# An LSTM and attention kernel: group preparation moved among the last LSTM steps, shifts moved, mask and maximum fused per head

### What does this kernel compute?

```python
def reference(x, adj, Wg0, bg0, Wg1, bg1, Wih, Whh, bih, bhh, W):   # x [64, 128, 128]
    h = relu(einsum('ts,bsh->bth', adj, x @ Wg0 + bg0))
    h = relu(einsum('ts,bsh->bth', adj, h @ Wg1 + bg1))
    for p in range(1, 5):                    # windows of p rows, one LSTM of p steps over each
        nw = 128 // p
        wins = h[:, :nw * p, :].reshape(B * nw, p, H)
        last = lstm_last(Wih[p-1], Whh[p-1], bih[p-1], bhh[p-1], wins)   # gates i, f, g, o
        h = h.at[:, arange(nw) * p + (p - 1), :].set(last.reshape(B, nw, H))
    x = layernorm(x + h)
    q, k, v = split_heads(x @ W)             # 4 heads of 32
    scores = q @ k.T / sqrt(32) + where(adj == 0, -inf, 0)
    return layernorm(x + softmax(scores) @ v)
```

### Which lines change?

- The head's slots have a table for each engine. On PE and ACT, k of the first group comes ahead of q and v; k and q are made after step 6 and v after step 7, with q of the first group in another bank. POOL does slots 8 to 10 after step 5 and 11 to 13 after step 6; DVE does slots 11 and 12 inside the last step, between its cell and its state.
- Shifts stand at the end of DVE's slot, behind the mask; that of the first norm one slot earlier.
- Mask and maximum: q is negated, a masked score gets +3e38, and one tensor_tensor_reduce for each head adds the mask and takes the least; the exponential has a scale of -1.
- The last graph: its y is made on DVE, and its power, shift, normalization and store are its own; the three graphs before it are normalized on ACT and stored by a transfer of their own.

```diff
+    MASKED = 3e38
     GB = 4
...
 
-        SLOTS_AFTER = {0: [0, 1, 2], 2: [3], 3: [4, 5, 6], 4: [7], 5: [8], 6: [9, 10], 7: [11]}
-        PE_SLOTS_AFTER = {0: [0, 1, 2], 2: [3], 3: [4, 5, 6], 4: [7], 5: [8], 6: [9], 7: [10, 11]}
...
+
+        PE_SLOTS_AFTER = {2: [3], 4: [7], 5: [8], 6: [9, 10], 7: [11]}
+        ACT_SLOTS_AFTER = {5: [8], 6: [9, 10], 7: [11]}
+        DVE_SLOTS_AFTER = {2: [3], 3: [4, 5], 4: [6, 7], 5: [8, 9], 6: [10]}
+        POOL_SLOTS_AFTER = {0: [0], 2: [4], 3: [6], 4: [7], 5: [8, 9, 10], 6: [11, 12, 13]}
+
+        def lstm_phase(engine, lstm_step, attention_slot, slots_after):
...
                 for t in graph_at(n, 4):
+                    if t == B - 1:
+                        break
                     g, slot = t // GB, t % GB
                     pool.wait_ge(attended_made, seen(t + 1))
...
                     nc.gpsimd.tensor_tensor(x1t_lo[:], x1_t, x1t_hi[:].bitcast(F32), ALU.subtract).then_inc(x1t_lo_made, 1)
+                for g in group_at(n, 20):
+                    if g == NG - 1:
+                        inverse_deviation(1, g, slice(0, GB - 1))
                 for g in group_at(n, 21):
-                    inverse_deviation(1, g)
+                    if g == NG - 1:
+                        inverse_deviation(1, g, slice(GB - 1, GB), 1)
+                    else:
+                        inverse_deviation(1, g)
...
                 for g in group_at(n, 22):
-                    pool.wait_ge(shift_made[1], seen(g + 1))
-                    pool.wait_ge(stored[g % 3], seen(16 * (g // 3)))
-                    alone(pool)
-                    if g == NG - 1:
-                        normalize(1, g, out_tile[:, g % 3], y[:, g % 3], range(3, GB)).then_inc(out_made, 1)
-                    else:
+                    if g < NG - 1:
+                        pool.wait_ge(shift_made[1], seen(g + 1))
+                        pool.wait_ge(stored[g % 3], seen(16 * (g // 3)))
+                        alone(pool)
                         normalize(1, g, out_tile[:, g % 3], y[:, g % 3], range(2))
...
-            lstm_phase(pool, lstm_step, attention_slot)
-            for n in range(HEAD, SLOTS):
+            lstm_phase(pool, lstm_step, attention_slot, POOL_SLOTS_AFTER)
+            for n in range(HEAD + 2, SLOTS):
                 attention_slot(n)
...
                     for h in range(HEADS):
                         last = nc.scalar.activation(by_head(prob[:, m])[:, h], by_head(masked[:, m])[:, h],
-                                                    ACT.Exp, bias=neg_max[:, m, h:h + 1])
+                                                    ACT.Exp, bias=least[:, m, h:h + 1],
+                                                    scale=-1.0)
...
-                for g in group_at(n, 9):
+                for g in group_at(n, 9 if n >= HEAD else 11):
...
-                for g in group_at(n, 10):
+                for g in group_at(n, 10 if n >= HEAD else 9):
...
-                for g in group_at(n, 11):
+                for g in group_at(n, 11 if n >= HEAD else 10):
                     act.wait_ge(q_made, seen(g + 1))
-                    nc.scalar.activation(q_t[:, g % 2], bank[:, KQV], ACT.Copy, scale=HD ** -0.5).then_inc(q_out, 1)
+                    nc.scalar.activation(q_t[:, g % 2], bank[:, queries_at(g)], ACT.Copy, scale=-HD ** -0.5).then_inc(q_out, 1)
...
-            lstm_phase(act, lstm_step, attention_slot)
+            lstm_phase(act, lstm_step, attention_slot, ACT_SLOTS_AFTER)
             for n in range(HEAD, SLOTS):
                 attention_slot(n)
+            act.wait_ge(shift_made[1], seen(NG))
+            act.wait_ge(stored[(NG - 1) % 3], seen(16 * ((NG - 1) // 3)))
+            for b in range(GB - 1):
+                last = nc.scalar.activation(out_tile[:, (NG - 1) % 3, of(b)], y[:, (NG - 1) % 3, of(b)], ACT.Identity,
+                                            bias=shift[:, 1, (NG - 1) % 2, b:b + 1], scale=rstd[:, 1, (NG - 1) % 2, b:b + 1])
+            last.then_inc(last_three_out, 1)
...
                 cell_of(s)
                 if s.first and s.stream == 0 and step_before(s, pair):
                     state_of(step_before(s, pair))
+                if s.done == ALL_STEPS:
+                    attention_slot(HEAD - 1)
+                    attention_slot(HEAD)
                 if not (s.last and s.stream == 1) or s.p == SKIPS and pair.number == 1:
...
                         dve.wait_ge(resid_made, seen(g + 1))
                     stats_of(0, g, b, resid[:, g % 2])
-                for g in group_at(n, 7):
-                    shift_of(0, g)
-                for g in group_at(n, 22):
-                    shift_of(1, g)
                 for t in graph_at(n, 4):
                     dve.wait_ge(rec_made, seen(t + 1))
...
                                             weighed[:, :, 0:HD],
                                             rec[:, t % 2].rearrange("p (h o) -> p h o", o=1).broadcast_to([128, HEADS, HD]),
                                             ALU.mult).then_inc(attended_made, 1)
+                    if t == B - 1:
+                        dve.wait_ge(attended_made, seen(B))
+                        nc.vector.tensor_tensor(y[:, t // GB % 3, of(t % GB)], attended[:, t % 2], x1[:, t // GB % 4, of(t % GB)],
+                                                ALU.add).then_inc(y_made, 1)
                 for t in graph_at(n, 0):
                     dve.wait_ge(scores_made, seen(t + 1))
                     dve.wait_ge(prob_made, seen(t - 1))
-                    nc.vector.tensor_tensor(by_head(masked[:, t % 2]), bank[:, SCORES:SCORES + HEADS, 0:T],
-                                            rows_of(mask[:], HEADS), ALU.add).then_inc(masked_made, 1)
+                    for h in range(HEADS):
+                        last = nc.vector.tensor_tensor_reduce(by_head(masked[:, t % 2])[:, h], bank[:, SCORES + h, 0:T], mask[:],
+                                                              1.0, 3.4e38, ALU.add, ALU.min, least[:, t % 2, h:h + 1])
+                    last.then_inc(max_made, 1)
                 for t in graph_at(n, 5):
                     moments_of(1, t // GB, t % GB)
                 for g, b in resid_graphs:
                     moments_of(0, g, b)
-                for t in graph_at(n, 0):
-                    dve.wait_ge(masked_made, seen(t + 1))
-                    nc.vector.tensor_reduce(neg_max[:, t % 2], by_head(masked[:, t % 2]), AX_X, ALU.max,
-                                            negate=True).then_inc(max_made, 1)
+                for g in group_at(n, 22):
+                    if g < NG - 1:
+                        shift_of(1, g)
+                for g in group_at(n, 20):
+                    if g == NG - 1:
+                        shift_of(1, g, slice(0, GB - 1))
+                for g in group_at(n, 6):
+                    shift_of(0, g)
                 for g in group_at(n, 3):
                     dve.wait_ge(ht_made, seen(g + 1))
                     dve.wait_ge(res_in, 16 * (g + 1))
...
                         dve.wait_ge(x1_made, seen(g - 1))
                     nc.vector.scalar_tensor_tensor(resid[:, g % 2], bank[:, TRANSPOSES], 0.5, x_res,
                                                    ALU.mult, ALU.add).then_inc(resid_made, 1)
-                for g in group_at(n, 22):
+                for g in group_at(n, 21):
                     if g == NG - 1:
-                        dve.wait_ge(shift_made[1], seen(g + 1))
-
+                        shift_of(1, g, slice(GB - 1, GB), 1)
+                        dve.wait_ge(shift_made[1], seen(NG + 1))
                         dve.wait_ge(stored[g % 3], seen(16 * (g // 3)))
-                        for b in range(3):
-                            last = nc.vector.tensor_scalar(out_tile[:, g % 3, of(b)], y[:, g % 3, of(b)], rstd[:, 1, g % 2, b:b + 1],
-                                                           shift[:, 1, g % 2, b:b + 1], ALU.mult, ALU.add)
-                        last.then_inc(last_out, 1)
-
-            lstm_phase(dve, lstm_step, attention_slot)
-            for n in range(HEAD, SLOTS):
+                        nc.vector.tensor_scalar(out_tile[:, g % 3, of(GB - 1)], y[:, g % 3, of(GB - 1)],
+                                                rstd[:, 1, g % 2, GB - 1:GB], shift[:, 1, g % 2, GB - 1:GB],
+                                                ALU.mult, ALU.add).then_inc(last_out, 1)
+
+            lstm_phase(dve, lstm_step, attention_slot, DVE_SLOTS_AFTER)
+            for n in range(HEAD + 1, SLOTS):
                 attention_slot(n)
         @block.tensor
...
                         pe.wait_ge(gate_active[GATE_O], seen(ALL_STEPS))
-                    pe.wait_ge(masked_made, seen(t))
+                    pe.wait_ge(max_made, seen(t))
                     for h in range(HEADS):
                         last = nc.tensor.matmul(bank[:, SCORES + h, 0:T], q_t[of(h, HD), g % 2, of(slot)],
```

(73 more changed lines are left out.)

### What did one profiled run look like?

How to read it: one execution, slowest core, us unless ns; L and a number is a source line. 1 busy time by engine, 2 the same in 40 slices (tenths; PEclk the granted TensorE clock), 3 DMA queues, 4 the chain that set the end, 5 groups by cost and what they waited for, 6 DMA issues and landing times. The chain is left out here.

```text
span 527.3 us, 10165 instructions
## 1 busy us (share of the span) xinstructions
PE 488.7 (93%) x3268; PEld 417.2 (79%) x3268; DVE 385.9 (73%) x914; ACT 367.8 (70%) x780; POOL 287.4 (55%) x390
## 2 busy tenths in 40 slices
PE   5999999799999899999999989499999999999993
PEld 4888888677777898899777767379888888888883
DVE  1578778867887766776766785558788887888883
ACT  1678877776755675666656645379888888888982
POOL 1256666742233323332322444556998899998865
PEclk9999999999999899999999999779999999999997
DMA  5511110000000000000000000000111221111101
GB/s 153 168 47 55 41 40 1 2 21 1 0 1 0 1 2 2 0 2 0 1 0 2 0 22 20 20 21 23 41 42 42 62 61 42 42 41 42 41 23 60
DMA packets 29957, 15.60 MB, mean 30 GB/s; under 512 B 945, under 2 KB 29905, under 8 KB 29905
## 3 DMA queue, kind: packets, MB, share of 16 engines
q1 hardware_dynamic: 29408, 14.62, 9.4%
q10 hardware_dynamic: 496, 0.34, 0.3%
HBM read 10.76 MB, written 4.19 MB: 28 GB/s over the span
## 5 line engine op out<-in xcount | busy, mean ns | idle before, releaser
L569 ACT ACTIVATE late<-bank,gate_bias 128x512 f32<-128x512 f32 (+1 forms) x252 | 144.7, 638 | 38.6 <-PE bank L925 34.5
L466 POOL TENSOR_TENSOR seq_lo<-late,seq_hi 128x512 fp32r<-128x512 f32 (+1 forms) x36 | 44.7, 1241 | 107.5 <-DVE seq_hi L729 102.1
L871 PE MATMUL bank<-seq_lo,wih_hi 128*128 128x512 f32 (+1 forms) x252 | 93.2, 370 | 4.0 <-POOL seq_lo L485 4.0
L866 PE MATMUL bank<-seq_hi,wih_hi 128*128 128x512 f32 (+1 forms) x252 | 94.8, 376 | 0.0
L867 PE MATMUL bank<-seq_hi,wih_lo 128*128 128x512 f32 (+1 forms) x252 | 93.0, 369 | 0.0
L628 ACT ACTIVATE late<-late,neg_max 128x128 f32<-128x128 f32 x256 | 81.5, 395 | 11.2 <-DVE neg_max L829 11.1
L466 POOL TENSOR_TENSOR state_lo<-late,state_hi 128x512 fp32r<-128x512 f32 (+1 forms) x36 | 43.5, 1208 | 75.4 <-DVE state_hi L729 74.1
L575 ACT ACTIVATE late<-late 128x512 f32<-128x512 f32 (+1 forms) x72 | 41.9, 582 | 57.6 <-DVE late L715 31.5
L724 DVE SCALAR_TENSOR_TENSOR late<-late 128x512 f32<-128x512 f32 (+1 forms) x72 | 53.0, 736 | 32.0 <-ACT late L575 24.8
L711 DVE SCALAR_TENSOR_TENSOR late<-late 128x512 f32<-128x512 f32 (+1 forms) x72 | 58.5, 812 | 16.7 <-ACT late L569 16.0
L1038 PEld LDWEIGHTS bank<-early,late 128*128 128x128 f32 x512 | 62.5, 192 | 10.2 <-ACT late L635 8.1
(11 more groups left out here) (93 smaller groups left out, 988.3 us busy)
## 6 DMA issues: line engine op xcount, KB each, us to landing
early<-in_x SPq DMA_DIRECT2D x32, 256.0 KB, 2.6
out_x<-late SPq DMA_DIRECT2D x16, 256.0 KB, 2.2
early<-in_L_gnn_Wih SPq DMA_DIRECT2D x1, 768.0 KB, 4.9
early<-in_L_gnn_Whh SPq DMA_DIRECT2D x1, 768.0 KB, 6.6
early<-in_L_gnn_Wih SPq DMA_DIRECT2D x1, 256.0 KB, 3.0
wqkv<-in_L_gnn_W ACTq DMA_DIRECT2D x1, 192.0 KB, 4.8
w<-in_L_gnn_Wg ACTq DMA_DIRECT2D x1, 64.0 KB, 2.4
adj_nat<-in_adj SPq DMA_DIRECT2D x1, 64.0 KB, 2.2
```

The source lines that it names most:

```text
L466: nc.gpsimd.tensor_tensor(lo, shaped(state[:, s.stream], s.p), hi.bitcast(F32), ALU.subtract).then_inc(state_lo_made, 1)
L569: nc.scalar.activation(gates[:, s.stream, gate, 0:COLS[s.p]], bank[:, gates_at(s, pair) + gate, 0:COLS[s.p]], ACT.Tanh, bias=gate_bias[:, ...
L866: nc.tensor.matmul(dst, hi, x_hi, start=start, stop=False)
L871: return nc.tensor.matmul(dst, hi, x_lo, start=False, stop=stop)
```

### How fast was the old version?

| | before |
|---|---|
| median of 3 runs | 528.5 us (527.36 to 529.53) |
| profiled execution, its own time | 528.99 us |
| its span in the trace | 527.3 us |
| PE busy | 488.7 us (93%) |
| PE weight loads (PEld) busy | 417.2 us (79%) |
| DVE busy | 385.9 us (73%) |
| ACT busy | 367.8 us (70%) |
| POOL busy | 287.4 us (55%) |
| mean granted TensorE clock | 0.978 |

### What did the forecast say?

No engine was taken as saturated: short waits couple them, and PE and POOL stop a group near 10.5 us. Attention 7.5, seam 4.5 and tail 1 sum to 13: 528.5 - 13 = 515.5 us, 508 to 525 in 8 of 10.

### What happened to the run time?

The edit saved 1.5% of the run time.

| | before | after |
|---|---|---|
| median of 5 runs | 528.5 us (527.36 to 529.76) | 521.04 us (519.39 to 523.06) |
| ratio after / before | | 0.9847, 95% interval 0.9809 to 0.9885 |
| profiled execution, its own time | 528.99 us | 523.06 us |
| its span in the trace | 527.3 us | 521.3 us |
| PE / PEld busy | 488.7 / 417.2 us | 490.1 / 422.3 us |

A forecast was written before the change was run, and what follows sets the result against it.

The forecast's parts named there:

- Steady attention: Groups of four graphs, about 11.0 us each, shorten to near 10.5: about 0.5 us times 15 groups, 7.5 us.
- PE would stop the group near 10.5: Steady attention: VectorE gets up to 1.9 us a group, but PE and POOL, about 10 us of work each, limit it.
- Moved behind the product, the shift should find its power done.: VectorE's queue in steady attention: the 1.11 us wait a group for GpSimd's power should go.
- The fusion of mask and maximum: VectorE, each graph: four 128-column operations, about 1.15 us, replace mask 0.68 and maximum 0.69, saving 0.2 us.
- The forecast way to a slower kernel: Fused operations cost 0.5 us each; VectorE limits groups at about 11.7 us, kernel near 533; slower by over 0.5%: 0.09.
- The seam between the last LSTM steps and attention: Earlier keys, queries and second-group x1 remove most of TensorE's waiting and half clock there: about 4.5 us.
- The first part: At the seam, keys and queries made before the last step should remove TensorE's wait for the first queries.
- TensorE's wait for x1 of the first group: Near 317 us in the head: said to stay, as that normalization keeps its place; no size given.
- The tail: Kernel's end: two VectorE normalizations (0.86 us together) and y's GpSimd hop go, one more power queues: about 1 us net.

### Why was the prediction right in its cause and too high in its sum?

The main cause of the measured 7.5 us (528.5 to 521.0) is the place of the shift in VectorE's queue. With the two shifts alone moved behind mask and maximum in the kernel before, it took 520.7 us. The group of four graphs takes 10.59 us wherever the shift stands behind the mask and 11.13 where it stands ahead, fused or not. On top of that move the other three parts (head, fusion, tail) bring nothing clear of the noise, 520.7 against 521.0 us. They aren't worth nothing by themselves: with the two shifts alone moved back in the kernel after, it took 524.6 us (522.1 to 528.0), 3.9 us less than before, and its trace has 3.3 of them in the head. So the gains of the parts don't add up, and why the head gives less beside the moved shift (1.3 us up to graph 8 in the trace after) stays open.

- **Steady attention, forecast 0.5 us times 15 groups, 7.5 us.** Right in cause and about in size: 0.54 us a group, and 6.7 us between graph 8 and the last one in the traces. PE then is busy 44.00 of 44 us, as forecast that PE would stop the group near 10.5. One half sentence was wrong: "Moved behind the product, the shift should find its power done." It doesn't. VectorE still stands 1.11 us for GpSimd's power once a group; what went is only what stood behind that wait.
- **The fusion of mask and maximum, forecast to save 0.2 us a graph of VectorE's work.** It saves more, since its four operations follow each other every 0.21 us and not every 0.29 as was reckoned: without it DVE is busy 4.8 us more in 44. It gains no time. With mask and maximum apart again the kernel took 519.4 us and the group stayed at 10.59. VectorE's sum of work was never what held the group, its wait in the wrong place was. The forecast way to a slower kernel, 0.5 us for an operation with its reduction, didn't come: one takes 0.285 us.
- **The seam between the last LSTM steps and attention, forecast 4.5 us. This is the step that failed.** In the traces the new order is 2.5 us ahead at the first graph and 1.3 at graph 8. The first part came true: TensorE no longer waits 3.0 us for the first queries, though it now waits 2.5 us for VectorE's mask and least value. But the prediction held that TensorE's wait for x1 of the first group (slot 8, which transposes it) "stays"; it was 0.7 us. It grew to 4.3 us. That x1 is set by GpSimd's normalization behind step 4's state, at the same time as before (317.7 us in both traces, once the 2.5 us are taken off by which the profiled execution of after was late before it reached the head). TensorE now came 2.2 us sooner, since it no longer waits 2.1 us for the sum in slot 7, and the four normalizations took 3.62 us instead of 2.22 beside VectorE's work. One long gap did what the two short ones, of 2.1 and 0.7 us, had not: the granted clock fell to half for 6.8 us. The half clock at the seam shrank from 13.7 to 6.8 us, so as much half clock as the change took from the seam came back at slot 8. With slot 8 of TensorE moved inside step 6 the wait was 1.4 us, the clock stayed full, and the kernel took 515.0 us, close to the 515.5 forecast. With 18 useless products in the gap, x1 as late as ever, it took 516.0 us. So most of the missing time is the clock behind the gap, not the gap (5.1 of 6.0 us by the medians, 3.1 of 5.5 in the traces up to graph 8). With the whole old head back the kernel took 521.7 us: the new order is worth 0.7 us by the medians as it stands, within the noise, and 1.2 us at graph 8 in the traces.
- **The tail, forecast 1 us.** From the last eviction to the end the trace shows 9.68 us against 10.14, so 0.5 us. Three effects are in it. With mask and maximum apart and the shift moved, this stretch takes 9.76 us with the old tail and 9.31 with the new one, so the new tail gives 0.45 us; the moved shift gives 0.4 (10.14 to 9.76), and the fusion takes as much back (9.31 to 9.68). The rows show a wait that is left: the power of the last graph queues behind GpSimd's other work. Its moments are ready near 516.3 us, its addition starts at 517.87. No run took this wait out.

```profile
516.08 0.18 DVE L809 BATCH_NORM_AGGREGATE moments<-stats 128x2 f32<-128x6 f32 x1
...
517.02 0.88 POOL L519 TENSOR_SCALAR late<-late,rstd,shift 128x128 f32<-128x128 f32 x2
...
517.87 0.19 POOL L509 TENSOR_TENSOR var_eps<-moments,eps 128x1 f32<-128x1 f32 x1
...
518.14 0.55 POOL L514 TENSOR_TENSOR rstd<-var_eps,minus_half 128x1 f32<-128x1 f32 x1
...
518.72 0.16 DVE L818 SCALAR_TENSOR_TENSOR shift<-moments,rstd 128x1 f32<-128x1 f32 x1 [1.50 <-POOL rstd L514]
```

### What carries over to other kernels?

In a pipeline of engines that are each some 83 to 97% busy, look for the wait that stands ahead of what the others need, and put it last in its queue: the wait may stay as long as it is, and moving two small operations was worth as much here as the whole change. Taking work from an engine with slack gained nothing here, though it was 4.8 us in 44. When waits are removed from TensorE's queue, ask which one all of that time now collects in: here a single long gap cost more in clock than the short ones it replaced, and moving independent products ahead of it removed most of the gap and the fall together.

### What did the runs show of the hardware?

**The clock behind a gap.** In a gap of 4.33 us on TensorE the granted clock fell to its lower level (1.2 instead of 2.4 GHz) and stayed there for 6.8 us, 5.3 of them behind the gap. In two other kernels with a wait of 4.3 us at this place, one without the fusion and one with the shift ahead, it was at the lower level for 6.8 us as well. With 18 products in the same gap it stayed at the upper. By the Trainium skill, "TensorE: Matmul & The Clock Gate", section "What's actually happening", the array's clock is gated by how busy TensorE has been of late; the traces agree, a stretch at 0.50 in the one and none at this place in the other.

**GpSimd beside VectorE.** Four normalizations of 128x128 on GpSimd take 1.74 us where nothing lengthens them (at 348.97 us in the trace after). In the head, beside VectorE's operations of 128x512 with two operands from SBUF, they took 3.62 us. The VectorE operation at 319.36 us took 1.42 us, where the same one took 0.69 before (at 318.49 us); it ran 0.85 us beside GpSimd's subtraction for the low half of a state and 0.57 beside the normalizations. The next one, 0.68 us, wasn't lengthened (timeline after):

```profile
318.95 1.28 POOL L479 TENSOR_TENSOR state_lo<-late,state_hi 128x512 fp32r<-128x512 f32 x1 [2.03 <-DVE shift L818]
...
319.36 1.42 DVE L735 SCALAR_TENSOR_TENSOR late<-late 128x512 f32<-128x512 f32 x1
...
320.21 3.62 POOL L519 TENSOR_SCALAR early<-early,rstd,shift 128x128 f32<-128x128 f32 x4
320.70 0.68 DVE L739 SCALAR_TENSOR_TENSOR late<-late 128x512 f32<-128x512 f32 x1
```

The Trainium skill, "SBUF — State Buffer", section "SBUF: two separate sides", says that VectorE and GpSimd share a pair of ports by an exclusive lock, also where the VectorE operation has two SBUF inputs and GpSimd's reads SBUF. The lengthening on both sides agrees with it; no run here took the overlap away, so it is a reading and not shown by experiment.

**A fused reduction is two instructions.** In the trace after, each tensor_tensor_reduce shows as one row of 0.285 us and one of 0.083 us that reads the accumulator; they overlap, so four with their reads take 0.86 us end to end, where the 512-column mask and reduction before took 0.68 and 0.67 us.
